# Attention's order within a quad, and the order of the first loads

## The diff under test

TensorE, ScalarE and VectorE get another order within a quad. st now stands ahead of s. In tiles 1 to 3 TensorE runs st, s, pv, st, s in place of s, st, s, st, pv; in tile 0 it runs st, st, s, pv, s. The small jobs move from the ends of tiles 0 to 3 to the places that the diff shows; ScalarE and VectorE take their parts of them in the matching order. In the first loads, the constant rows have one semaphore for each of the two stack buffers, the first quad's rows of maxima (top_rows(0)) are queued ahead of the second batch element's constants, V and stacks, and TensorE waits for each buffer's constants at its first use.

```diff
     for u in range(U):
         for t in range(TB):
-            for pi in range(2):
-                if u + 2 < U:
-                    order.append(("s", 8 * (u + 2) + 2 * t + pi))
-                order.append(("st", 8 * u + 2 * t + pi))
+            ahead = [("s", 8 * (u + 2) + 2 * t + pi) for pi in range(2) if u + 2 < U]
+            now = [("st", 8 * u + 2 * t + pi) for pi in range(2)]
+            order += now + ahead if t == 0 else now[:1] + ahead[:1] + now[1:] + ahead[1:]
...
-        def work_of(u, t):
-
-            if t == 0:
-                return ("top", u + 1, 0) if u + 1 < U else None
-            if t == 2:
-                return ("turn_o", u - 1, 0) if u >= 1 else None
+        def work_of(u, which):
+
             b, q = u // Q, u % Q
-            if b >= 1 and q == 1:
-                return "turn", b - 1, t // 2
-            if b >= 1 and q == 2:
-                return "final", b - 1, t // 2
-            return None
-
-        def step_before(u, t):
-            return (u, t - 1) if t else (u - 1, TB - 1)
+            if b >= 1 and q in (1, 2):
+                return "turn" if q == 1 else "final", b - 1, which
+            return None, None, None
...
+            def load_consts(i):
+                for r in range(2):
+                    sp.dma_start(f32(stack[0][i][64 * r + MASK0:64 * r + TOP0, :, :]),
+                                 o_unit[0][0:M, :].unsqueeze(1).broadcast_to([M, PAIRS, N])).then_inc(const_rows[i], 16)
+                    sp.dma_start(f32(stack[1][i][64 * r + TOP0:64 * r + ROWS, :, :]),
+                                 o_unit[1][0:2, :].unsqueeze(1).broadcast_to([2, PAIRS, N])).then_inc(const_rows[i], 16)
+
             load_stack(0, 0)
             sp.wait_ge(consts, 3)
-            for i in range(2):
-                for r in range(2):
...
+            load_consts(0)
+            load_v(0)
             load_stack(0, 1)
-            for b in range(2):
-                load_v(b)
+            top_rows(0)
+            load_consts(1)
+            load_v(1)
             load_stack(1, 0)
             load_stack(1, 1)
-            top_rows(0)
...
             high_top(0)
             for u in range(U):
                 for t in range(TB):
+                    if t == 1:
+                        if u >= 1:
+                            take_pv(u - 1)
+                        if u + 1 < U:
+                            high_top(u + 1)
                     exp(u, t, 0)
-                    name, which, part_of = work_of(*step_before(u, t)) or (None, None, None)
-                    if name == "top":
-                        high_top(which)
-                    elif name == "turn":
+                    exp(u, t, 1)
+                    name, which, part_of = work_of(u, t // 2)
+                    if name == "turn" and t in (1, 3):
                         high_on(which, part_of)
-                    exp(u, t, 1)
-                    if t == 0 and u >= 1:
-                        take_pv(u - 1)
...
             for u in range(U):
                 for t in range(TB):
-                    if u + 2 < U:
-                        max_of(8 * (u + 2) + 2 * t)
-                    name, which, part_of = work_of(*step_before(u, t)) or (None, None, None)
-                    if name == "turn_o":
-                        take_o(which)
-                    elif name == "final":
+                    if t == 1 and u + 1 < U:
+                        low_top(u + 1)
+                    for pi in range(2):
+                        if u + 2 < U:
+                            max_of(8 * (u + 2) + 2 * t + pi)
+                    name, which, part_of = work_of(u, t // 2)
+                    if name == "turn" and t in (1, 3):
+                        low_on(which, part_of)
+                    elif name == "final" and t in (1, 3):
                         add_final(which, part_of)
-                    if u + 2 < U:
-                        max_of(8 * (u + 2) + 2 * t + 1)
-                    if name == "top":
-                        low_top(which)
-                    elif name == "turn":
-                        low_on(which, part_of)
+                    if t == 2 and u >= 1:
+                        take_o(u - 1)
...
                 if k % 16 == 0:
                     pe.wait_ge(stack_here[b % 2][q // 2], LOADS * (b // 2 + 1))
+                    if b < 2 and q == 0:
+                        pe.wait_ge(const_rows[b], 16 * 4)
...
-            pe.wait_ge(const_rows, 16 * 8)
...
             for u in range(U):
                 for t in range(TB):
-                    for pi in range(2):
-                        if u + 2 < U:
-                            s_pair(8 * (u + 2) + 2 * t + pi)
-                        st_pair(8 * u + 2 * t + pi)
+                    k, ahead = 8 * u + 2 * t, 8 * (u + 2) + 2 * t
+                    if t == 2:
+                        batch_work(u, 0)
+                    if t == 3 and u >= 1:
+                        o_by_token(u - 1)
+                    st_pair(k)
+                    if t == 0:
+                        st_pair(k + 1)
+                    if u + 2 < U:
+                        s_pair(ahead)
                     if t:
                         pv(u, t - 1)
+                        st_pair(k + 1)
                     elif u >= 1:
                         pv(u - 1, TB - 1)
...
+                    if u + 2 < U:
+                        s_pair(ahead + 1)
+                    if t == 0 and u + 1 < U:
+                        top_by_query(u + 1)
+                    if t == 3:
+                        batch_work(u, 1)
```

More of the change, by code:

```diff
@@ L1229, in phase_attention @@
         ps_w = ps("ps_w", [P, N])
-        consts, const_rows = sem("consts"), sem("const_rows")
+        consts, const_rows = sem("consts"), [sem(f"const_rows{i}") for i in range(2)]
         stack_here = [[sem(f"stack_here{i}{g}") for g in range(KD)] for i in range(2)]
@@ L1590, in final, with batch_work @@
                 taken[0] = fin_ready, 2 * b + o + 1
-            pe.wait_ge(const_rows, 16 * 8)
+            def batch_work(u, which):
+                name, b, part_of = work_of(u, which)
+                if name == "turn":
+                    turn(b, part_of)
+                elif name == "final":
+                    final(b, part_of)
             for k in range(8):
```

## The computation

```python
B, N, D = 16, 512, 256; H = 16; HD = 16; BS = 64; M = N // BS
qkv = (x @ qkv_w.T).reshape(B, N, 3, H, HD).transpose(2, 0, 3, 1, 4)
q, k, v = qkv[0], qkv[1], qkv[2]
qb = q.reshape(B, H, M, BS, HD).mean(axis=3)
kb = k.reshape(B, H, M, BS, HD).mean(axis=3)
c = einsum('bhmd,bhnd->bhmn', qb, kb) * SCALE
thresh = top_k(c, 1)[0][..., -1:]
block_mask = (c >= thresh) | eye(M)
tmask = repeat(repeat(block_mask, BS, axis=2), BS, axis=3)
scores = where(tmask, einsum('bhqd,bhkd->bhqk', q, k) * SCALE, -inf)
out = einsum('bhqk,bhkd->bhqd', softmax(scores), v)
return out.transpose(0, 2, 1, 3).reshape(B, N, D) @ proj_w.T + proj_b
```

## The kernel as it stood

| what | before |
|---|---|
| median of 3 executions | 1970.35 us (1954.67 to 1982.38) |
| the profiled execution | 1985.15 us, span 1983.4 us |
| PE (TensorE) busy in the span | 1415.6 us, 71% |
| DVE (VectorE) busy | 1124.3 us, 57% |
| ACT (ScalarE) busy | 854.2 us, 43% |
| POOL (GpSimd) busy | 612.2 us, 31% |
| 1300 to 1500 us: PE, DVE, ACT busy of 200 | 152.45, 129.48, 108.88 us |
| granted TensorE clock, 1300 to 1500 us | 0.91 of full speed |

### Profiler output for the unedited kernel

The page is one execution under the profiler, slowest core; times in us unless marked ns, Lnnn a source line. Parts: engine busy times, 40 slices in busy tenths (PEclk is TensorE's granted clock), DMA queues, the critical chain, the costliest instruction groups (busy, mean ns, idle before and its releaser), DMA issues.

```text
span 1983.4 us, 25880 instructions
## 1 busy us (share of the span) xinstructions
PE 1415.6 (71%) x8536; PEld 833.1 (42%) x8537; DVE 1124.3 (57%) x1621; ACT 854.2 (43%) x1199; POOL 612.2 (31%) x726
## 2 busy tenths in 40 slices
PE   5616424999975999824777777777777777777777
PEld 2205213888865888821232333233323333233233
DVE  6583102666654555515657666766666667666662
ACT  2202001334423555511646555655555556554654
POOL 2107774000025666600223222322222223221340
PEclk9957555999967999965989999999989999898998
DMA  5504102666564555676454545454545455445310
GB/s 176 164 3 133 63 2 85 222 216 219 213 213 159 160 163 162 150 115 111 86 95 89 91 92 99 90 91 94 98 83 97 97 94 101 88 95 88 71 52 22
DMA packets 141457, 225.36 MB, mean 114 GB/s; under 512 B 21624, under 2 KB 102904, under 8 KB 134712
## 3 DMA queue, kind: packets, MB, share of 16 engines
q1 hardware_dynamic: 124216, 188.43, 40.7%
q0 software_dynamic: 17152, 35.74, 6.9%
HBM read 132.08 MB, written 90.32 MB: 112 GB/s over the span
## 4 chain that ended last, share of the span: by engine, by line
PE 27%; DVE 17%; DMA 8%; SPq 2%; issue 2%; ACT 0%; another core or an unknown queue 0%; DVEq 0%; ACTq 0%
DVE at_top L1446 15%; PE at_ps_pv L1547 10%; DMA at_stack<-at_top_part 7%; PE at_ring L1522 6%; PE at_ring L1535 5%; PE at_ps_w L472 3%; PE at_ps_w L1565 2%; SPq L1289 2%; PE at_ps_w L1575 1%; DVE at_on_part L1470 1%; DMA at_stack<-at_o_unit 1%; PE at_ps_w L1558 1%; SPq L1311 0%; SPq L1313 0%; DVE at_top_part L1451 0%
## 5 line engine op out<-in xcount | busy, mean ns | idle before, releaser
L1446 DVE TENSOR_REDUCE at_top<-at_ring 128x2 f32<-128x1024 f32 x512 | 612.1, 1221 | 398.2 <-PE at_ring L1522 391.1
L1400 ACT ACTIVATE at_pt<-at_ring 128x1024 f32<-128x1024 f32 x512 | 521.5, 1024 | 468.5 <-PE at_ring L1535 457.4
L1535 PE MATMUL at_ring<-at_stack 58*128 58x512 f32 x1024 | 242.8, 473 | 253.0 <-DVE at_top L1446 204.8
L1547 PE MATMUL at_ps_pv<-at_pt,at_vx 128*32 128x512 f32 x2048 | 299.9, 660 | 1.5 <-ACT at_pt L1400 0.8
L1522 PE MATMUL at_ring<-at_stack 56*128 56x512 f32 x1024 | 246.5, 478 | 40.2 <-DMA at_stack<-at_o_unit 36.1
L1535 PEld LDWEIGHTS at_ring<-at_stack 58*128 58x128 f32 x1024 | 102.6, 197 | 371.2 <-DVE at_top L1446 309.1
L1358 POOL COPY at_vx<-at_v_raw 128x256 f32<-128x256 f32 x64 | 25.2, 396 | 742.6 <-PE at_ps_pv L1547 697.6
L1002 POOL DMA_INDIRECT ex_xg<-scratch_xn,ex_stage x144 | 141.2, 981 | 81.3 <-POOL ex_stage L996 54.2
L1522 PEld LDWEIGHTS at_ring<-at_stack 56*128 56x128 f32 x1024 | 104.8, 201 | 145.3 <-issue 76.6
L598 POOL DMA_INDIRECT scratch_table<-sh_stage_token,sh_stage_place x128 | 126.2, 986 | 48.8 <-issue 41.5
L1367 POOL DMA_INDIRECT at_yg<-scratch_y,at_stage x128 | 122.5, 957 | 39.8 <-issue 31.1
(11 more groups left out here) (179 smaller groups left out, 2251.1 us busy)
## 6 DMA issues: line engine op xcount, KB each, us to landing
scratch_qk<-sh_qk_part SPq DMA_DIRECT2D x128, 256.0 KB
at_stack<-scratch_qk SPq DMA_DIRECT2D x128, 256.0 KB
scratch_y<-ex_y SPq DMA_DIRECT2D x72, 256.0 KB
at_stack<-scratch_qk SPq DMA_DIRECT2D x128, 128.0 KB
x_in<-in_x SPq DMA_DIRECT2D x16, 512.0 KB, 4.6
scratch_xn<-xn SPq DMA_DIRECT2D x16, 512.0 KB, 3.2
sh_part<-in_x SPq DMA_DIRECT2D x16, 512.0 KB
scratch_v<-sh_v_out SPq DMA_DIRECT2D x16, 512.0 KB
```

The costliest lines, as they stand in the source:

```text
L1400: nc.scalar.activation(pt[t][:, pi], ring[place["st", k] % RING][:], ACT.Exp, scale=float(HD) ** -0.5).then_inc(exp_ready, 1)
L1446: v.tensor_reduce(top[u % 2][:].rearrange("p (r c) -> p r c", r=2)[:, :, 4 * pi + t], ring[place["s", k] % RING][:], AX, ALU.max).then_inc ...
L1535: last = nc.tensor.matmul(ring[place["st", k] % RING][:, r, :], stack[1][b % 2][rows, 2 * q + pi, t * P:(t + 1) * P], stack[0][b % 2][rows ...
L1547: last = nc.tensor.matmul(ps_pv[32 * i:32 * i + 32, :], vx[:, t, 4 * (u % Q) + i, :], pt[t][:, i % 2, i // 2, :], start=(t == 0), stop=(t ...
```

## Forecast, written ahead of the run

The prediction took attention to be bound by TensorE's wait for the row maximum, 3.3 us a quad. From 1970 us it subtracted 105 for the quads and 10 for the first loads: 1855 us, range 1800 to 1935.

## Measured

The kernel now needs 3.2% less time.

The kernel after took 1914.59 us (median of 10 executions, 1888.55 to 1934.4), the kernel before 1972.65 us (median of 10, 1954.67 to 1984.29). The medians differ by 58 us, half of the 115 us that were forecast. Counting only the fast executions, those within 1.5% of the fastest of the same kernel, the ratio is 0.9675, with a 95% interval of 0.9617 to 0.9733. The profiled execution of the kernel after took 1920.8 us, its span is 1919.1 us.

The account below looks back on a forecast made before the run.

Parts of the forecast that it names:

- The wait for the maximum is covered: In attention, PV and a product pair between a row maximum and its bank's reuse cover the maximum's 1.24 us.
- A loop of 2.96 us through the exponential is left, and costs about 0.8 us a quad: In attention, the loop left is 0.45 + 0.99 + 0.50 + 1.02 us; about 0.8 of 3.3 us waiting a quad stays.
- VectorE doesn't become the limit: In attention, VectorE, with 351.0 us of row maxima in 600 us, does not set the pace.
- Half of the quads are held by the rows' DMA, for an average gain of 1.7 us a quad: In attention, the DMA of the maxima's rows holds half the quads; the gain is about 105 us over 62 quads.
- The first loads win 10 us: At attention's start, the first rows' DMA falls from 22.63 to about 8 us, partly lost at the second quad.
- The strongest way to the other side: In attention, late rows hold every quad at 16.4 us and second-batch stacks cost 15 us, giving 1985 us.

## Looking back

### Why the prediction was right in direction and twice too large

The forecast was 1855 us, a gain of 115; the measured gain was 58 us. The time lies inside the range of 1800 to 1935 because the range reached down to a gain of 35 us, not because the sum was right. The main cause of the measured outcome: the new order of st, s and PV took away nearly all of TensorE's wait for the row maxima (120.4 to 5.8 us in 600), but in every second quad that time went into a longer wait for the rows of maxima, whose DMAs stood in the queue behind 1,664 KB of stack loads (four DMAs of 256 KB, four of 128, two of 64) and 512 KB more (the wait grew from 18.1 to 77.7 us in 600). With those rows issued ahead of the loads and nothing else changed, the kernel took 1745.87 us, in a set of runs in which the kernel before took 1937.86; without that it took 1914.59, against 1972.65 before.

- *The wait for the maximum is covered.* Right. With PV and a product pair between a maximum and the reuse of its bank, the wait fell from 3.3 to 0.15 us a quad.
- *A loop of 2.96 us through the exponential is left, and costs about 0.8 us a quad.* The loop was right, the cost too high. From one PV to the next the trace after has 3.05 us (1405.45 to 1408.50); TensorE waits for the exponential 13.4 us in 600, 0.35 us a quad.
- *VectorE doesn't become the limit.* Right: 370.9 us of maxima in 600.
- *Half of the quads are held by the rows' DMA, for an average gain of 1.7 us a quad.* This term failed. Half of the quads are held, as said, but the average gain was 0.9 us: -1.6, 3.4, 0.9 and 1.0 us for the four quads of a batch element, q = 0 to 3, of which q = 0 and q = 2 load stacks. The prediction's own terms give less than 1.7: of 3.3 us a quad 0.8 stays, so a free quad gains 2.5 us, and with nothing from the held half the average is 1.25, or about 1882 us in the sum. The 1.7 counts about 0.9 us for each held quad, for which it gave no reason. The two free quads gave 2.2 us each, near the 2.5; the two held ones lost 0.7 us together, because their length isn't TensorE's. In a quad with q = 0 it was 17.3 us before and 16.9 us after from the first stack load to the landing of the rows, with either order of the engines. That stretch didn't shrink when TensorE had less to wait for elsewhere; TensorE waited longer in it. The row that showed it stood in the trace before (7.80 us of DMA at the end of a quad), but 18.1 us of idle in 600 made it look small. An idle time says how much later the second limit comes than the first, not how far the second lets the first come down.
- *The clock wasn't in the sum.* In the trace after, TensorE's granted clock falls to 0.54 (1.2 of 2.4 GHz for nearly all of the stretch from 1400.80 to 1404.20 us) after a wait of 3.3 us for the rows, so such a held quad pays twice. The same 4928 matmuls of the attention stage kept TensorE busy for 808.0 us before the change and 840.8 us after it. These 32.7 us, about 0.5 us a quad, compare with the 57 us by which the forecast was too high; with the rows ahead of the loads the matmuls took 781.1 us. They are not a loss beside that of the held quads: the slow stretch stands right behind the wait for the rows, and is part of why those quads gave nothing. The Trainium skill, page "TensorE: Matmul & The Clock Gate", Part 1, gives the clock of an idle or cold TensorE as half of the full clock; the 1.79 us of PV after such a wait, against 1.06 later, agree.
- *The first loads win 10 us.* Too high: with the first loads and their semaphores changed alone, the attention stage was 1.4 us shorter; added to the new order, they made it 4.7 us shorter. With them alone the first quad's maxima were transposed 25.7 us sooner, and the second quad waited 17.62 us for its own rows behind the stacks that had been moved. The prediction named that mechanism and undersized it.

The strongest way to the other side, late rows that hold every quad at 16.4 us, happened in half of them, at 17.7 and 18.3 us. The Trainium skill, page "DMA: Bandwidth & Descriptors", section "Queues, rings and completion order", says that each DMA engine consumes a queue's descriptors in ring order. The runs agree: behind the loads the four small rows landed 11.9 and 13.3 us after the issue of the first of them began (1418.10 and 1387.54 us), and where nothing stood ahead they were there 7.3 us after it at the latest (issue from 1406.13 us, the st that needs them at 1413.40 us). Whether a queue of their own would do as well as an earlier place was not tried.

With the rows ahead of the loads in both kernels, the whole change is worth 161 us of the attention stage (1057.6 to 896.3 us), 2.6 us a quad. The forecast of 1.7 us a quad was thus too low for the order itself and too high for the order with the queue as it stands.

### What to carry to other kernels

Before counting a gain on an engine, work out how short each stretch can get by the second limit: for a transfer that closes a loop, from the issue of what stands ahead of it in the queue to its landing. If that is the length of the stretch already, the gain there is zero, however small the idle time beside it looks. A small transfer that the next stage waits for goes into the queue ahead of bulk loads that are needed much later: here two lines, moved in SyncE's program, shortened the attention stage by 169 us with the new order of the engines and by 65 us with the old one, where the new order by itself gave 52 us.

### What the runs showed of the hardware

A DMA wait of 3 to 5 us cost TensorE more than its idle time: the granted clock was 0.54 in the first tile behind one of 3.28 us and 0.50 behind one of 4.81 us, 0.90 on average between 1300 and 1500 us in the kernel after, and 0.99 with the rows ahead of the loads. In the kernel before, issuing the rows ahead of the loads took 29.0 us of waiting away and shortened the stage by 64.9 us, with the granted clock up from 0.91 to 1.00 between 1300 and 1500 us. TensorE was no busier there: 151.4 of 200 us at 1.00, 152.5 at 0.91, with the waits for the row maximum, 3.3 us a quad, still in place. What went away were 15 waits for the rows, of 1.0 to 2.9 us each.
